# Gather indices cast one turn ahead, two columns per handshake, and store landings looked for one group on

**Trace summary.** The page is one execution under the profiler, slowest core; times in us unless marked ns, Lnnn a source line. Parts: engine busy times, 40 slices in busy tenths (PEclk is TensorE's granted clock), DMA queues, the critical chain, the costliest instruction groups (busy, mean ns, idle before and its releaser), DMA issues. The chain is left out here.

```text
span 7329.2 us, 122931 instructions
## 1 busy us (share of the span) xinstructions
PE 5267.9 (72%) x25493; PEld 3933.9 (54%) x25543; DVE 4415.8 (60%) x14744; ACT 2666.0 (36%) x7622; POOL 3224.4 (44%) x3961
## 2 busy tenths in 40 slices
PE   4731999994264967777775388884997998777675
PEld 3420666664243945555564256653564776566564
DVE  7772777773113469999998488883333112788603
ACT  0000566553001515555554111111442333677411
POOL 1776777765543027777774300003321000577312
PEclk7565999996685579999998599996997999899687
DMA  9121434443363312222222355553441000566343
GB/s 351 50 65 52 108 106 107 107 95 88 115 173 89 83 41 58 58 58 57 58 58 49 67 171 183 174 162 113 122 129 35 9 13 8 143 158 157 58 164 112
DMA packets 843805, 734.18 MB, mean 100 GB/s; under 512 B 405868, under 2 KB 742310, under 8 KB 843250
## 3 DMA queue, kind: packets, MB, share of 16 engines
q1 hardware_dynamic: 634722, 375.09, 18.5%
q0 software_dynamic: 124736, 296.50, 14.6%
q10 hardware_dynamic: 84176, 60.72, 2.5%
HBM read 519.10 MB, written 215.01 MB: 100 GB/s over the span
## 5 line engine op out<-in xcount | busy, mean ns | idle before, releaser
L966 POOL DMA_INDIRECT l3e_rows<-table,l3e_idx x440 | 439.9, 1000 | 804.8 <-DVE l3e_onehot L923 676.7
L2888 PE MATMUL l1e_ps_row<-net_ident,l1e_logit 128*128 128x128 f32 x1760 | 307.7, 324 | 296.9 <-DVE l1e_logit L3076 283.0
L966 POOL DMA_INDIRECT l1e_rows<-table,l1e_idx x440 | 433.0, 984 | 197.5 <-issue 91.8
L966 POOL DMA_INDIRECT l0e_rows<-table,l0e_idx x440 | 435.1, 989 | 174.3 <-issue 130.5
L2944 ACT ACTIVATE l1e_weighted<-l1e_rows,l1e_power 128x64 f32<-128x64 f32 x1760 | 463.0, 334 | 14.7 <-ACT l1e_power L2935 7.3
L744 POOL DMA_INDIRECT records_by_src<-l0n_rec_src,l0n_pos_at_src x390 | 396.5, 1017 | 134.5 <-issue 109.1
L2888 PEld LDWEIGHTS l1e_ps_row<-net_ident,l1e_logit 128*128 128x128 f32 x1760 | 237.9, 164 | 370.1 <-issue 307.3
L1213 PE MATMUL l0e_ps_w<-l0e_wf,l0e_hidT 128*128 128x256 f32 x1760 | 411.6, 387 | 1.6 <-DVE l0e_hidT L1149 1.6
L1213 PEld LDWEIGHTS l0e_ps_w<-l0e_wf,l0e_hidT 128*128 128x128 f32 x1760 | 327.0, 191 | 125.9 <-issue 83.4
L2810 DVE CUSTOM_DVE_ANT_0 l1e_masked<-l1e_ps_row,l1e_outside 128x256 f32<-128x256 f32 x880 | 331.2, 421 | 95.5 <-PE l1e_ps_row L2888 93.7
L2483 POOL DMA_DIRECT2D outputs<-l1fg_y x32 | 23.0, 718 | 763.1 <-DVE l1fg_y L2443 763.1
(11 more groups left out here) (746 smaller groups left out, 15202.5 us busy)
## 6 DMA issues: line engine op xcount, KB each, us to landing
counts<-l1f_total ACTq DMA_DIRECT2D x384, 128.0 KB
l1fg_w_in<-in_L_ffn_W SPq DMA_DIRECT2D x32, 1024.0 KB
l1fg_w_out<-in_L_ffn_W SPq DMA_DIRECT2D x32, 1024.0 KB, 5.7
records_by_dst<-l0n_blank_dst SPq DMA_DIRECT2D x1, 32560.0 KB
l3e_rec<-records_by_dst SPq DMA_DIRECT2D x110, 296.0 KB
l2d_counts<-counts SPq DMA_DIRECT2D x208, 128.0 KB, 2.6
l2d_counts<-counts POOLq DMA_DIRECT2D x192, 128.0 KB, 2.9
l3fg_w_in<-in_L_ffn_w SPq DMA_DIRECT2D x16, 1024.0 KB, 4.9
```

Source lines behind the costliest of these rows:

```text
L966: pool.indirect_dma_start(at(self.rows[b], k, self.width), None, self.table, bass.IndirectOffsetOnAxis(self.idx[b][:, k:k + 1], 0)).then_i ...
L2888: ins = pe.transpose(ps_row[:, side, lo:lo + P], logit[b][:, c:c + 1].to_broadcast([P, P]), net.ident[:, :])
```

**Starting point.**

| | us |
|---|---|
| time, median of 3 runs | 7316.85 |
| profiled execution, its own time | 7330.76 |
| span in its profile | 7329.2 |
| PE busy | 5267.9 (72%) |
| DVE busy | 4415.8 (60%) |
| POOL busy | 3224.4 (44%) |
| ACT busy | 2666.0 (36%) |

**Reference program.**

```python
x = x + L0_gnn(layernorm(x), edge_attr_64, edge_weight1, src, dst)   # filter network on edges, segment_sum
x = x + L0_ffn(layernorm(x))        # 8 experts, top 2, hidden 256
x = x + L1_gnn(layernorm(x), edge_attr_16)                           # GATv2, 4 heads
x = x + L1_ffn(layernorm(x))        # 8 experts, top 2, hidden 1024
x = x + L2_gnn(layernorm(x))                                         # four GCN convolutions
x = x + L2_ffn(layernorm(x))        # dense mix of 8 experts
x = x + L3_gnn(layernorm(x), edge_attr_128)                          # GAT, 1 head
x = x + L3_ffn(layernorm(x))        # 8 experts, top 1, hidden 1024

# L0_gnn:  W = (ssp(edge_attr_64 @ Wf1 + bf1) @ Wf2 + bf2) * edge_weight1
#          m = segment_sum(h[dst] * W, src);  ssp(m @ Wo1 + bo1) @ Wo2 + bo2
# L3_gnn:  a = leaky_relu(sum((h[src] + edge_attr_128 @ We.T) * attn));  a = softmax of a over each dst
#          relu(segment_sum(h[src] * a, dst))
```

**Change tried.** It does three things. The cast of the gather index (`find`) gets a semaphore of its own and lag 0 on VectorE, and every other VectorE step of the edge stages gets a lag one larger; in layer 3 `find` also moves to the head of the turn. In the numbering, TensorE and VectorE hand over pairs of columns, with four halves of two PSUM banks instead of one half of each. In the expert groups, GpSimd looks for the landing of a store one group later, just before it waits for that group's output.

```diff
 # numbering: VectorE
-                side = (b * self.COLUMNS + c) % 2
-                dve.wait_ge(self.run_ready, g * self.COLUMNS + c + 1)
-                dve.tensor_tensor_reduce(self.picked[side][:, 0:CELLS], ..., self.ps[:, side, 0:CELLS], ...).then_inc(self.taken, 1)
+                j = g * self.COLUMNS + c
+                if j % 2 == 0:
+                    dve.wait_ge(self.run_ready, j // 2 + 1)
+                ins = dve.tensor_tensor_reduce(self.picked[j % 4][:, 0:CELLS], ..., self.run_ps(j), ...)
+                if j % 2:
+                    ins.then_inc(self.taken, 1)
+                elif c == self.COLUMNS - 1:
+                    ins.then_inc(self.odd_taken, 1)
 # numbering: TensorE
-            pe.wait_ge(self.taken, j + 1)
+            if j % 2 == 0:
+                pe.wait_ge(self.taken, j // 2 + 1)
...
-            pe.matmul(out, own, at(self.upto_low, i, CELLS), start=False, stop=True).then_inc(self.run_ready, 1)
+            ins = pe.matmul(out, own, at(self.upto_low, i, CELLS), start=False, stop=True)
+            if j % 2:
+                ins.then_inc(self.run_ready, 1)
 # gather
     def gather_batch(self, pool, q, b):
-        pool.wait_ge(self.hot_ready, q + 1)
+        pool.wait_ge(self.idx_ready, q + 1)
         pool.wait_ge(self.rows_free, q + 1)
...
+    def find(self, eng, q, i, b):
+        eng.wait_ge(self.rec_loaded[b], i * 16 + 16)
+        eng.tensor_copy(self.idx[b][:, :], self.column(b, self.placed.far)).then_inc(self.idx_ready, 1)
+
+    def hot(self, eng, q, i, b):
+        eng.wait_ge(self.hot_free, q + 1)
+        mark_nodes(eng, self.net, self.onehot[b], self.column(b, self.placed.near)).then_inc(self.hot_ready, 1)
 # edges of layer 0: VectorE
-            skewed(dve, (0, lambda q, i, b: g.hot(dve, q, i, b)), (2, message), (1, hide), (3, add))
+            skewed(dve, (0, lambda q, i, b: g.find(dve, q, i, b)), (1, lambda q, i, b: g.hot(dve, q, i, b)),
+                   (3, message), (2, hide), (4, add))
 # edges of layers 1 and 3: VectorE (the lags inside tops_of and add go from 3 to 4 and from 4 to 5)
-            early, middle, late, hot = ((2, lambda q, i, b, part=part: part(dve, q, i, b)) for part in logits.vector_steps())
-            ends = ((3, fall), add(0), late, add(1)) if UNITS > 1 else (late, (0, hot[1]), (3, fall), add(0), add(1))
-            skewed(dve, *units[:UNITS + 1], (3, raise_first), *units[UNITS + 1:], early, (3, raise_second), middle, *ends)
+            early, middle, late, find, hot = ((lag, lambda q, i, b, part=part: part(dve, q, i, b)) for lag, part in
+                                              zip((3, 3, 3, 0, 1), logits.vector_steps()))
+            ends = ((4, fall), add(0), late, add(1)) if UNITS > 1 else (late, hot, (4, fall), add(0), add(1))
+            skewed(dve, find, *units[:UNITS + 1], (4, raise_first), *units[UNITS + 1:], early, (4, raise_second), middle, *ends)
 # expert groups: GpSimd
             def store(g, i, b):
                 if beside:
                     scatter.scatter(pool, g, i, b)
+                if not isinstance(g, int) or g:
+                    pool.wait_ge(stored[1 - b], (i + b) * 16)
+                    pool.sem_inc(y_free, 1)
                 pool.wait_ge(y_ready, (g + 2) * TILES)
                 pool.sem_inc(pool_tick, 1)
                 pool.dma_start(to.outputs[bass.ds(g * SLICE, SLICE), :]..., tiled(y[b][:, :], D)).then_inc(stored[b], 16)
-                pool.wait_ge(stored[b], i * 16 + 16)
-                pool.sem_inc(y_free, 1)
...
+            for b in range(2):
+                pool.wait_ge(stored[b], 16 * (to.groups // 2))
```

More of the change, by code:

```diff
@@ L479, in __init__ @@
         self.posf_left = s.sb("cell_posf_left", [P, 1])
-        self.picked = [s.sb(f"cell_picked{b}", [P, KEYS]) for b in range(2)]
+        self.picked = [s.sb(f"cell_picked{b}", [P, KEYS]) for b in range(4)]
         self.of_column = s.sb("cell_of_column", [self.ROWS, self.PARTS * CELLS], BF16)
@@ L509, in __init__ @@
         self.taken = s.sem("cell_taken")
+        self.odd_taken = s.sem("cell_odd_taken")
         self.meta_ready = s.sem("cell_meta_ready")
@@ L518, in upto_ps, with run_ps @@
         return bank[:, c // 2 % 2, lo:lo + CELLS]
+    def run_ps(self, j):
+        return self.ps[:, j // 2 % 2, j % 2 * 256:j % 2 * 256 + CELLS]
     def pool(self, pool):
@@ L601, in take_group @@
             for c in range(self.COLUMNS):
-                side = (b * self.COLUMNS + c) % 2
-                dve.wait_ge(self.run_ready, g * self.COLUMNS + c + 1)
-                dve.tensor_tensor_reduce(self.picked[side][:, 0:CELLS], self.hot[b][:, c * KEYS:c * KEYS + CELLS],
-                                         self.ps[:, side, 0:CELLS], 1.0, 0.0, ALU.mult, ALU.add,
-                                         self.posf[b][:, c:c + 1]).then_inc(self.taken, 1)
+                j = g * self.COLUMNS + c
+                if j % 2 == 0:
+                    dve.wait_ge(self.run_ready, j // 2 + 1)
+                ins = dve.tensor_tensor_reduce(self.picked[j % 4][:, 0:CELLS], self.hot[b][:, c * KEYS:c * KEYS + CELLS],
+                                               self.run_ps(j), 1.0, 0.0, ALU.mult, ALU.add, self.posf[b][:, c:c + 1])
+                if j % 2:
+                    ins.then_inc(self.taken, 1)
+                elif c == self.COLUMNS - 1:
+                    ins.then_inc(self.odd_taken, 1)
         def put_group(g, b):
-            dve.wait_ge(self.taken, g * self.COLUMNS + self.COLUMNS + 2)
+            dve.wait_ge(self.taken, (g + 1) * self.COLUMNS // 2 + 2)
+            if (g + 1) * self.COLUMNS % 2:
+                dve.wait_ge(self.odd_taken, g // 2 + 1)
             dve.sem_inc(self.tick, 1)
@@ L682, in tensor @@
                 pe.wait_ge(self.hot_ready, g + self.GROUPS + 2)
-            out = self.ps[:, (g % 2 * self.COLUMNS + c) % 2, 0:CELLS]
+            out = self.run_ps(j)
             own = self.ident[0:self.ROWS, row:row + 1].to_broadcast([self.ROWS, P])
-            pe.wait_ge(self.taken, j + 1)
+            if j % 2 == 0:
+                pe.wait_ge(self.taken, j // 2 + 1)
             pe.matmul(out, self.before[:, :], self.hot[g % 2][:, c * KEYS:c * KEYS + CELLS], start=True, stop=False)
             pe.matmul(out, own, at(self.upto_high, i, CELLS), start=False, stop=False)
-            pe.matmul(out, own, at(self.upto_low, i, CELLS), start=False, stop=True).then_inc(self.run_ready, 1)
+            ins = pe.matmul(out, own, at(self.upto_low, i, CELLS), start=False, stop=True)
+            if j % 2:
+                ins.then_inc(self.run_ready, 1)
 class Scatter:
@@ L939, in __init__ @@
         self.rec_loaded = [s.sem(f"rec_loaded{b}") for b in range(RING)]
+        self.idx_ready = s.sem("idx_ready")
         self.hot_ready = s.sem("hot_ready")
@@ L983, in columns, with hot_tiles @@
         return self.rec[b][:, k * self.n + c:k * self.n + c + w]
-    def hot(self, eng, q, i, b, tick=None):
+    def find(self, eng, q, i, b):
[4 more added lines that the diff above has]
+        mark_nodes(eng, self.net, self.onehot[b], self.column(b, self.placed.near)).then_inc(self.hot_ready, 1)
+    def hot_tiles(self, eng, q, i, b, tick):
         eng.wait_ge(self.rec_loaded[b], i * 16 + 16)
         eng.wait_ge(self.hot_free, q + 1)
[L989 to L998, removed]
+        eng.sem_inc(tick, 1)
+        eng.tensor_copy(self.idx[b][:, :], self.column(b, self.placed.far)).then_inc(self.idx_ready, 1)
+        for k in range(BATCH):
+            ins = eng.tensor_scalar(at(self.onehot[b], k, P), self.net.columns[:, :], self.column(b, self.placed.near, k),
+                                    None, ALU.is_equal)
+        ins.then_inc(self.hot_ready, 1)
     def wait_rows(self, eng, i, b):
@@ L2813, in step @@
                     ins.then_inc(topped, 1)
-                return 3, step
+                return 4, step
             def raise_first(q, i, b):
@@ L2855, in step @@
                     ins.then_inc(total_ready, 1)
-                return 4, step
+                return 5, step
             units = [tops_of(k, h0) for k in range(TWO) for h0 in range(0, heads, 2)]
-            early, middle, late, hot = ((2, lambda q, i, b, part=part: part(dve, q, i, b)) for part in logits.vector_steps())
-            ends = ((3, fall), add(0), late, add(1)) if UNITS > 1 else (late, (0, hot[1]), (3, fall), add(0), add(1))
-            skewed(dve, *units[:UNITS + 1], (3, raise_first), *units[UNITS + 1:], early, (3, raise_second), middle, *ends)
+            early, middle, late, find, hot = ((lag, lambda q, i, b, part=part: part(dve, q, i, b)) for lag, part in
+                                              zip((3, 3, 3, 0, 1), logits.vector_steps()))
+            ends = ((4, fall), add(0), late, add(1)) if UNITS > 1 else (late, hot, (4, fall), add(0), add(1))
+            skewed(dve, find, *units[:UNITS + 1], (4, raise_first), *units[UNITS + 1:], early, (4, raise_second), middle, *ends)
         @block.tensor
@@ L3001, in gather, with find @@
```

(8 more changed lines are left out.)

**After the run.** Faster: a run takes 1.6% less time than it did.

The changed kernel takes 7205.11 us (7193.51 to 7207.03, 8 runs) against 7317.0 us (7313.25 to 7329.01, 8 runs): ratio 0.9843, 95% interval 0.9832 to 0.9853, or 112 us less.

What follows compares the result with a forecast made beforehand. A shortened wait was taken to move the end only where it ends last. Savings of 55 + 12 + 2 + 1 = 70 us took 7316.85 to 7247 us, 8 times in 10 between 7208 and 7288.

Steps and rivals of the forecast that it cites:

- Layer 1's edges only shift uniformly: nothing.: Edge stage of layer 1: all steps move by the same amount, so 0 us saved.
- The expert groups: Layer 0's expert groups: GpSimd sets the pace; about 60% of its 92.9 us store stalls go, 55 us saved.
- Layer 3's edges: Edge stage of layer 3: extra turn hides VectorE's 48.2 us row waits, GpSimd leaves 19.7 to win; 12 us saved.
- Layer 0's edges: Edge stage of layer 0: GpSimd waits 43.8 us for marks, VectorE and TensorE alternate unmoved; 2 us saved.
- the numbering: Stage before layer 0's first gather: GpSimd's scatter runs behind and ends it; earlier positions save 1 us.
- The way to a slower end: Layer 3: cast needs records earlier; half of 110 turns stalling 6.1 us would give 7594 us; slower had chance 0.05.

**Why the prediction was wrong.**

**What made the kernel faster** is GpSimd, twice. In layer 0's expert groups it no longer waits for its store to land before the next scatter: with that edit alone the kernel took 7247.72 us against 7319.45, 72 us less. In layer 1's edges its gathers no longer wait for its own marks of the near nodes: with that edit alone it took 7273.78 us, 46 us less. The third piece, the cast one turn ahead with its shifted lags, changed nothing by itself (7322.53 us, ratio 0.9992 to 1.0011). The three add up to 114 us; the whole change measured 112. The pairs of columns in the numbering were not tried alone.

**The step that failed: "Layer 1's edges only shift uniformly: nothing."** The forecast followed the lags and missed that the gather routine, whose wait the change moves from the marks to the cast, is shared by all edge stages. In layer 1 GpSimd itself casts the index and then makes four marks; its gathers waited for the last mark, with 0.82 us of stillness in each of 110 batches before the first gather. Released by the cast they follow the marks after 0.17 us. GpSimd's idle time ahead of the gathers fell from 197.5 to 118.7 us. What reached the end is read on VectorE, which is busy for 1147 of that stage's 1289.6 us: with this edit alone the stage won 44 us, 35 of them because two lines of VectorE instructions that run beside GpSimd's got shorter (319.3 to 284.2 us together) and 8 because VectorE waited less for GpSimd's multiplies.

The shift itself was not free either. It lost 17 us again in the same stage: with the old lags back in layer 1, and all else changed, the stage took 1242.9 us instead of 1259.7 and the kernel 7183.51 us. The lags as such were not the cause: they made VectorE's unrolled start 47 instructions shorter, and in that place its loop paused for 1.75 us at each jump back. With the new lags and the loop put 47 instructions later the pause was gone and the stage took 1243.9 us. So the stage won 30 us net where nothing was forecast.

**The expert groups: mechanism right, term mis-sized.** The forecast took 60% of the stalls for store landings, 55 us of 92.9, since records and weights would crowd the transfers. Measured were 72 us in the time, with that edit alone, and 75 us in the stage (263.5 to 188.6). Only 17.7 us came back, as waits for edge records in 11 of the groups; 19 of the 31 steps from store to store took about GpSimd's own 5.47 us.

**Layer 3's edges: right.** 12 us forecast, 10.7 us in the two traces: VectorE's waits for rows fell from 48.2 to 13.6 us, but GpSimd's pauses were only 19.7 us to begin with, and fell to 9.5. The stage took 603.0 to 608.7 us in the three traces with the cast as before and 593.7 to 601.6 us in the seven with it one turn ahead, so the gain is clear and its size is known to some 5 us.

**Layer 0's edges and the numbering: too small to tell.** 2 and 1 us were forecast, 0.7 and 2.3 us read from the two traces. Layer 0's edges took 942.6 to 942.7 us in the three traces with the old cast and 941.9 to 943.6 us in the seven with the new: no gain is shown. Layer 0's first gather came at 706.9 to 708.2 us in four traces with the numbering as before and at 704.4 to 707.7 us in six with the pairs. The numbering itself got faster, its last position at 375.3 us instead of 408.5, but the scatter behind it on GpSimd paces the stage.

**The way to a slower end**, VectorE's cast waiting for records in layer 3, did not come: one wait of 3.1 us in the whole stage.

**What to carry to other kernels.**

When a change touches a helper, list every stage that calls it and ask of each what its wait was for: a wait for an engine's own last instruction costs that engine time (0.82 us against 0.17 here), even where nobody else needs the result. Then ask how the time saved reaches the engine that sets the stage's length: here most of it came as shorter instructions there, not as shorter waits. In the expert groups the engine that set the pace waited for a landing that it did not need yet, and 75 of the 93 us came back; its own work per group (5.47 us) was a better floor to count from than a discount on the stalls. And when only the place of a loop in an engine's program moves, look at its first step after the jump back: an idle time with no releaser, once per loop, is the sign, and so are more packets on a queue that carries instructions (109 against 9).

**What the runs showed of the hardware.**

A loop's place in the program cost VectorE about 1.75 us each time it jumped back. The loop of 295 instructions in layer 1 showed that stall once in five batches in one place; 47 instructions further on it showed none (stage 1243.9 us instead of 1259.7); and 256 further on it showed it again, with the lags of before (1259.4 us instead of 1242.9). The Trainium skill (Runtime: NRT & Kernel Launch, section Instruction fetch mechanics) says that an engine streams its instructions in blocks of 256, holds two of them, and has to fetch when a branch jumps to one it no longer holds. By that rule a loop of 295 instructions lies in two blocks or in three, an estimate from the page's figure, and 47 instructions can decide which. The traces agree as far as they go: with either set of lags the place alone decided, the stall was back at 256 further on, and where the loop stalls one instruction queue moved 109 packets in the stage instead of 9, five more of 8 KiB for each of the 20 jumps. That the stall returns every 256 instructions rests on the one distance tried, and which packet ends the pause was not followed.

In layer 1 the same VectorE instruction (a multiply and maximum of a tile with itself) took 677 ns at the shortest and 2495 ns at the longest, beside GpSimd's 1.27 us multiplies; its mean by line, before and after:

```profile
L3054 DVE SCALAR_TENSOR_TENSOR l1e_e<-l1e_e 128x512 f32<-128x512 f32 x220 | 290.7, 1321 | 3.9
```

```profile
L3081 DVE SCALAR_TENSOR_TENSOR l1e_e<-l1e_e 128x512 f32<-128x512 f32 x220 | 259.3, 1179 | 8.6 <-issue 4.7
```

The starts and ends in the trace before say beside what it was slow: the 101 of the 220 that overlap one of these multiplies took 1354 to 2495 ns, the other 119, nearly all beside gathers, 677 to 732 ns. The multiplies themselves kept to 1261 to 1292 ns, so only VectorE was held. VectorE's sum of a tile in PSUM and one in SBUF took 677 to 692 ns, beside a multiply or not. The Trainium skill (SBUF — State Buffer, section Who interferes with whom) says that a VectorE instruction with two inputs in SBUF contends with a GpSimd instruction that reads SBUF, since its second input comes through a read interface that both share. The trace agrees, for VectorE's side. With the earlier release of the gathers alone this line took 265.0 us instead of 290.7; no run moved the multiplies by themselves.
